# Attention walk of a graph network layer: ACT's order of source copy and exponent

## The chip, the cores and the metric

One core of a Trainium2 chip runs the whole program. The metric is the device time of one execution in microseconds.

## The reference, cut to what matters

The model has two layers, each with a graph part and a mixture of experts, over 6250 nodes of width 256 and 100000 edges sorted by destination. The change lies in the graph part of the second layer, an attention over edges with 4 heads of 64:

```python
h = (x @ W).reshape(N, H, C)
a_src = einsum('nhc,hc->nh', h, att_src)
a_dst = einsum('nhc,hc->nh', h, att_dst)
e = leaky_relu(a_src[src] + a_dst[dst], negative_slope=0.2)
m = segment_max(e, dst)
p = exp(e - m[dst])
denom = segment_sum(p, dst)
out = relu(segment_sum(p / denom[dst] * h[src], dst) + bias)
```

## The kernel before, in words

`program` runs the stages one after the other: a plan of the edges' walk, the aggregation walk of the first layer, its convolution, a mixture, the projection, the maxima of the logits, the attention walk (`attend`), its finish, and the second mixture. Each stage writes every engine's instruction stream by hand, with semaphores between the engines.

The attention walk goes over the edges in 440 steps. A group is 2 x 128 edges; there are 391 groups, and a step is a group seen against one tile of 128 destination nodes, so a group that spans two tiles takes two steps. For each step s:

- POOL gathers the projected rows of the sources by indirect DMAs, 128 rows each, two a group, into a ring of 8 groups (`rows`, L458). Every row carries 256 values and 4 source logits. SP passes on each landing (`landed`, L2237) and each buffer that has become free (`freed`, L2241).
- DVE builds the one-hot matrix of the edges' destinations (`one_hot`, L2280).
- PE turns it (`turn`, L2351), and ACT copies the turned matrix from PSUM (`copy_turned`, L2255).
- PE multiplies it with the table of the tile's destination logits and maxima (`spread`, L2342, result `ps_logit`).
- ACT copies the source logits out of the gathered rows (`bring_source`, L2262). It reads two numbers of the step from a table into registers first (value loads, L380 and L383), and waits for the rows to have landed and for `source_added` of two steps before, since `source` has two buffers.
- DVE adds them to `ps_logit` (`add_source`, L2288), bends (`bend`, L2294) and subtracts the maximum (`subtract_maximum`, L2300, which signals `z_ready`).
- ACT takes the exponent (`exponent`, L2269), and DVE multiplies the rows with it (`weigh`, L2308).
- PE multiplies the one-hot matrix with the weighted rows (`product`, L2359), and DVE adds the result to the tile's sums (`add`, L2322).

The engines are kept apart by a software pipeline. `steps(eng, lags, stages)` writes pass i of an engine as a row of stages, each for step i minus its lag, in the order of the two tuples. Eight passes are written out at the head, the others stand in a loop of eight passes a turn, and the last few are written out behind it. The lags and orders are: PE spread 2, turn 1, product 5; DVE one_hot 0, find_tile 6, add_source 3, add 6, bend 3, weigh 4, subtract_maximum 3; ACT copy_turned 1, exponent 3, bring_source 2. An engine takes its instructions strictly in this order. The spread of step s also waits for `z_ready` of step s-2, whose PSUM buffer it writes over.

Of the kernel before, what the change touches and what calls it, by code (L numbers as in the profile page):

```python
# [574 lines left out]
def after(eng, sem, value):  # L575

    if not isinstance(value, int) or value > 0:
        eng.wait_ge(sem, value)
# [1599 lines left out]
def attend(nc, a):  # L2178
# [3 lines left out]
    with Stage(nc, "att") as st:  # L2182
# [25 lines left out]
        def steps(eng, lags, stages):  # L2208


            end = max(lags)

            def run(t, u):
                i = t * RING + u
                for lag, stage in zip(lags, stages):
                    if isinstance(i, int) and not 0 <= i - lag < STEPS:
                        continue
                    stage(i - lag, (u - lag) % RING, t - (lag > u))

            for u in range(RING):  # L2220
                run(0, u)
            with eng.Fori(1, STEPS // RING) as t:
                for u in range(RING):
                    run(t, u)
            for u in range(end):
                run(STEPS // RING, u)

        @block.sync
        def _(sp):
            picks.bring_first(sp)  # L2230
            tables.load(sp)
            sp.wait_ge(tables.loaded, tables.count)

            def pass_on(g, u):
                picks.bring_next(sp, g, u)
                sp.wait_ge(rows_in[u % RING], landed_by(g, u % RING))
                sp.sem_inc(landed, 1)  # L2237
                if not isinstance(g, int) or g >= RING // 2:
                    done = tables.steps_until_done(sp, g - RING // 2)
                    sp.wait_ge(rows_weighted, done)  # L2240
                    sp.sem_inc(freed, 1)  # L2241

            each_group(sp, pass_on, 2 * RING)
# [5 lines left out]
        @block.scalar  # L2249
        def _(act):  # L2250
            def copy_turned(s, u, ring):
                act.wait_ge(turned, s + 1)

                after(act, logit_ready, s - 1)
                act.activation(hot_turned[:, u % 2, :, :], ps_hot[u % 2][:, :, :], ACT.Copy).then_inc(turned_copied, 1)  # L2255

            def bring_source(s, u, ring):
                place = tables.place_of(act, s)
                needed = tables.groups_needed(act, s)
                act.wait_ge(landed, needed)  # L2260
                after(act, source_added, s - 1)
                act.activation(source[:, u % 2, :, :], rows[:, ds(place, 1), :, D:W1H].rearrange("p o g h -> p (o g) h"),  # L2262
                               ACT.Copy).then_inc(source_brought, 1)

            def exponent(s, u, ring):
                act.wait_ge(z_ready, s + 1)

                after(act, product_ready, s + 1 - WRING)
                act.activation(weighted[:, u % WRING, :, D:W1H], z[:, u % 2, :, :], ACT.Exp).then_inc(p_ready, 1)  # L2269

            act.wait_ge(tables.loaded, tables.count)
            steps(act, (1, 3, 2), (copy_turned, exponent, bring_source))

        @block.vector
        def _(dve):
# [197 lines left out]
```

## Time and profile before

| | us |
|---|---|
| median of 3 runs | 4909.5 (4908.38 to 4910.15) |
| the profiled execution, its own time | 4903.62 |
| its span, first to last instruction | 4901.8 |
| PE busy in the span | 3541.1 (72%) |
| DVE busy | 2715.5 (55%) |
| ACT busy | 1507.5 (31%) |
| POOL busy | 2514.8 (51%) |
| granted TensorE clock, mean | 0.701 |

The table gives shares of the whole span, which holds stages of quite different kinds. PE is TensorE's matmuls, PEld its weight loads, DVE VectorE, ACT ScalarE, POOL GpSimd, SP SyncE. A row of the timeline gives an instruction's start and duration, and in brackets how long the engine had idled before it and what ended that. "issue" means that nothing in the profile ended it: the engine's sequencer was at work, with a value load for example.

### The profile page before, as it was taken

To read this page: it belongs to the slowest core of one execution; us is meant where nothing else is said; L and a number is where in the kernel's file an instruction comes from. 1 tells how busy PE (TensorE), PEld (TensorE's weight loads), DVE (VectorE), ACT (ScalarE), POOL (GpSimd) and SP (SyncE) were. 2 spreads that over 40 slices of the span, in tenths; PEclk is the share of its full clock that TensorE was granted. 3 is DMA by queue.
4 is the path that set the end of the run, shared out by engine and by line. 5 is a ranking of instruction groups with operands and counts; after the bars stand their busy time and mean duration, and the time that the engine had idled before them with its cause. 6 is when DMAs were issued, how large, how long until landed. Compare 5 with 4: busy or idle time off the path is not lost. (4 is left out here: it accounts for less than half of the span.)

```text
span 4901.8 us, 86838 instructions
## 1 busy us (share of the span) xinstructions
PE 3541.1 (72%) x15317; PEld 2695.0 (55%) x15318; DVE 2715.5 (55%) x7981; ACT 1507.5 (31%) x3632; POOL 2514.8 (51%) x2504
## 2 busy tenths in 40 slices
PE   3766666669996569836770788888888888846583
PEld 1434344447775459835660566666666666626583
DVE  5333333338887745478992544444444444468455
ACT  1333333335553346522220122222222222212362
POOL 4777777745453533306775444444444444415442
PEclk6777777779997679969995555555555555555797
DMA  5333333330001333241000222222222222212446
GB/s 178 104 105 105 105 105 105 104 104 10 14 14 29 106 103 98 75 148 24 3 3 15 70 64 63 64 65 64 63 66 64 63 66 63 65 34 100 121 125 202
DMA packets 260085, 377.75 MB, mean 77 GB/s; under 512 B 94738, under 2 KB 194343, under 8 KB 259756
## 3 DMA queue, kind: packets, MB, share of 16 engines
q0 software_dynamic: 105312, 262.64, 18.8%
q1 hardware_dynamic: 144092, 112.44, 8.1%
q10 hardware_dynamic: 10608, 1.88, 0.3%
q8 instruction: 24, 0.39, 0.0%
q14 instruction: 49, 0.40, 0.0%
HBM read 295.16 MB, written 81.08 MB: 77 GB/s over the span
## 5 line engine op out<-in xcount | busy, mean ns | idle before, releaser
L458 POOL DMA_INDIRECT att_rows<-projected,att_picked x782 | 781.3, 999 | 845.4 <-SPq L2241 626.3
L563 PE MATMUL agg_part<-agg_rows,agg_hot 128*128 x1760 | 679.6, 526 | 322.6 <-ACT agg_rows L513 140.0
L2359 PE MATMUL att_part<-att_weighted,att_hot 128*128 128x260 f32 x1760 | 906.0, 670 | 1.9 <-DVE att_weighted L2308 1.9
L458 POOL DMA_INDIRECT agg_rows<-normed,agg_picked x782 | 744.3, 952 | 282.5 <-issue 213.0
L563 PEld LDWEIGHTS agg_part<-agg_rows,agg_hot 128*128 128x128 f32 x1760 | 399.7, 251 | 602.0 <-issue 550.9
L2342 PEld LDWEIGHTS att_ps_logit<-att_table,att_hot_turned 128*128 128x128 f32 x1760 | 408.0, 322 | 525.6 <-issue 525.6
L2342 PE MATMUL att_ps_logit<-att_table,att_hot_turned 128*128 x1760 | 444.4, 358 | 207.0 <-DVE att_z L2300 205.2
L2359 PEld LDWEIGHTS att_part<-att_weighted,att_hot 128*128 128x128 f32 x1760 | 516.4, 323 | 88.6 <-DVE att_weighted L2308 3.8
L513 ACT ACTIVATE agg_rows<-agg_rows,agg_group_weight 128x256 f32<-128x256 f32 x782 | 355.0, 501 | 666.6 <-DMA agg_rows<-normed,agg_picked 666.6
L535 DVE TENSOR_TENSOR sums<-sums,agg_part 128x257 f32 x440 | 186.5, 424 | 630.0 <-PE agg_part L563 628.0
L2288 DVE TENSOR_TENSOR att_z<-att_source,att_ps_logit 128x8 f32<-128x8 f32 x440 | 71.4, 162 | 639.0 <-ACT att_source L2262 635.8
L1492 POOL DMA_INDIRECT results<-mix_experts_result,mix_experts_result_id x220 | 213.4, 970 | 373.9 <-DVE mix_experts_result L1584 340.1
L2308 DVE TENSOR_TENSOR att_weighted<-att_rows,att_weighted 128x512 f32<-128x512 f32 x440 | 304.4, 692 | 176.5 <-issue 176.5
L1991 POOL DMA_INDIRECT maxima_got<-source_logit,maxima_picked x266 | 277.6, 1044 | 88.2 <-issue 76.8
L2269 ACT ACTIVATE att_weighted<-att_z 128x8 f32<-128x8 f32 x440 | 91.8, 209 | 732.6 <-DVE att_z L2300 732.6
L2351 PE MATMUL att_ps_hot<-att_ident,att_hot 128*128 128x128 f32 x880 | 217.3, 348 | 102.0 <-DVE att_hot L2280 102.0
L1128 POOL DMA_INDIRECT slots<-mix_route_row_out,mix_route_slot_id x196 | 194.5, 992 | 164.3 <-DVE mix_route_slot_id L1296 108.3
L2031 PE MATMUL maxima_ps_rows<-maxima_table,maxima_row_hot_turned 128*128 128x196 f32 x1032 | 206.7, 343 | 98.3 <-ACT maxima_row_hot_turned L2014 98.3
L2262 ACT ACTIVATE att_source<-att_rows 128x8 f32 x440 | 91.7, 208 | 532.0 <-issue 421.0
L2031 PEld LDWEIGHTS maxima_ps_rows<-maxima_table,maxima_row_hot_turned 128*128 128x128 f32 x1032 | 167.9, 190 | 116.3 <-ACT maxima_row_hot_turned L2014 61.3
L771 POOL TENSOR_TENSOR conv_layer_work<-conv_layer_work,conv_shift 128x1024 f32<-128x1024 f32 x49 | 125.8, 2568 | 188.3 <-ACT conv_layer_work L734 188.3
L2322 DVE TENSOR_TENSOR attention_sums<-attention_sums,att_part 128x260 f32 x440 | 186.9, 425 | 31.5 <-PE att_part L2359 1.4
(361 smaller groups left out, 6700.4 us busy)
## 6 DMA issues: line engine op xcount, KB each, us to landing
mix_experts_rows<-slots SPq DMA_DIRECT2D x110, 258.0 KB
mix_sum_got<-results SPq DMA_DIRECT2D x28, 896.0 KB
agg_rows<-normed,agg_picked POOLq DMA_INDIRECT x782, 2.8
att_rows<-projected,att_picked POOLq DMA_INDIRECT x782, 2.8
projected<-attention_sums SPq DMA_DIRECT2D x7, 910.0 KB
nodes<-x SPq DMA_DIRECT2D x7, 896.0 KB, 12.4
normed<-nodes SPq DMA_DIRECT2D x7, 896.0 KB, 5.5
conv_x_in<-x SPq DMA_DIRECT2D x49, 128.0 KB, 2.0
```

What stands on the lines that cost most here:

```text
L458: pool.indirect_dma_start(rows[:, half * U + u, g, 0:width], None, source, bass.IndirectOffsetOnAxis(picks.picked[:, at, u * GE + g:u * GE ...
L513: last = act.activation(x, x, ACT.Copy, scale=tables.weight[:, ds(g, 1), i])
L563: last_mm = pe.matmul(part[u % 2][:, :], hot[:, u % HOT, g, :], rows[:, ds(place, 1), g, :].rearrange("p o d -> p (o d)"), start=(g == 0), ...
L1128: pool.indirect_dma_start(slots, bass.IndirectOffsetOnAxis(slot_id[:, par, i:i + 1].bitcast(U32), 0), row_out[:, par, i // 2, :], None).th ...
L1492: pool.indirect_dma_start(results, bass.IndirectOffsetOnAxis(result_id[:, u, k:k + 1].bitcast(U32), 0), result[:, u % 2, k, :], None).then ...
L1991: pool.indirect_dma_start(got[:, half, c, :], None, a.logit_dram.ap(), bass.IndirectOffsetOnAxis(picked[:, half, c:c + 1].bitcast(U32), 0) ...
L2031: mm = pe.matmul(out, row_hot_turned[:, 1 - par, q, :], table[:, :, :].rearrange("p h a -> p (h a)"), start=True, stop=True)
L2308: dve.tensor_tensor(out, x, p[:, :, :, None].to_broadcast([P, GE, H, C]), ALU.mult).then_inc(rows_weighted, 1)
L2322: dve.tensor_tensor(total, total, part[u % 2][:, :], ALU.add).then_inc(added, 1)
L2342: mm = pe.matmul(ps_logit[u % 2][:, g, :], hot_turned[:, u % 2, g, :], table[:, ds(j, 1), k, :].rearrange("p o d -> p (o d)"), start=k == ...
L2351: mm = pe.transpose(ps_hot[u % 2][:, g, :], hot[:, u, g, :], ident[:, :])
L2359: mm = pe.matmul(part[u % 2][:, :], hot[:, u, g, :].bitcast(F32), weighted[:, u % WRING, g, :], start=(g == 0), stop=(g == GE - 1))
```

## The change

On ACT the source copy of the next step moves from behind the exponent to ahead of it. Lags, waits and instructions stay what they are.

```diff
             act.wait_ge(tables.loaded, tables.count)
-            steps(act, (1, 3, 2), (copy_turned, exponent, bring_source))
+            steps(act, (1, 2, 3), (copy_turned, bring_source, exponent))
```

ACT, a piece of the difference inside the walk's loop; L380 and L383 are the value loads, L2262 the source copy, L2269 the exponent, L2255 the copy of the turned matrix, and L578 and L2252 register arithmetic for the waits:

```order
 L2262 ISA
 L2262 ACTIVATE att_source<-att_rows 128x8
+L578 REGISTER_ALU
+L2269 ACTIVATE att_weighted<-att_z 128x2x4
 L2252 REGISTER_ALU
 L578 REGISTER_ALU
 L2255 ACTIVATE att_hot_turned<-att_ps_hot 128x256
-L578 REGISTER_ALU
-L2269 ACTIVATE att_weighted<-att_z 128x2x4
 L380 ISA
 L380 TENSOR_LOAD att_step_rows
```

The exponent stood between the turned copy and the value loads; now it stands behind the source copy, and the next turned copy follows it.

ACT at the end of the loop, a piece of the difference around its branch:

```order
 L2262 ISA
 L2262 ACTIVATE att_source<-att_rows 128x8
+L2269 ACTIVATE att_weighted<-att_z 128x2x4
 L2222 REGISTER_ALU
 L2222 COMPARE_AND_BRANCH
 L2255 ACTIVATE att_hot_turned<-att_ps_hot 128x256
-L2269 ACTIVATE att_weighted<-att_z 128x2x4
```

The last exponent of a turn of the loop is now ahead of the branch, and the passes behind the loop follow the same new order. The instruction streams of PE, DVE, POOL and SP are the same as before.

## Rows read from the trace of the kernel before

**Rows 1.** Windows: stretch, length, busy PE, PEld, DVE, ACT, POOL, PEclk, DMA share, GB/s
```profile
600.00:700.00 100.00, 68.27 (x180) 40.22 (x180) 34.52 (x90) 35.83 (x80) 75.92 (x80) 0.77 0.37 105
2724.50:2739.00 14.50, 12.90 (x40) 9.21 (x41) 7.32 (x26) 3.22 (x13) 11.15 (x12) 0.50 0.39 102
3600.00:3700.00 100.00, 87.36 (x273) 62.45 (x273) 47.86 (x162) 20.83 (x81) 48.18 (x49) 0.50 0.24 64
4339.50:4342.00 2.50, 1.14 (x4) 0.68 (x4) 1.77 (x5) 0.21 (x1) 0.00 (x0) 1.00 0.00 0
```

**Rows 2.** Waits of 2720 to 4345 us: total us, times, longest
```profile
ACT att_weighted L2269 <- DVE att_z L2300: 732.6, 439, 1.9
DVE att_z L2288 <- ACT att_source L2262: 635.8, 439, 1.8
...
PE att_ps_logit L2342 <- DVE att_z L2300: 205.2, 435, 1.9
```

**Rows 3.** Timeline of ACT, 3603 to 3608 us: start, duration, and idle time before with releaser
```profile
3603.23 0.21 ACT L2269 ACTIVATE att_weighted<-att_z 128x8 f32<-128x8 f32 x1 [1.76 <-DVE att_z L2300]
3604.65 0.21 ACT L2262 ACTIVATE att_source<-att_rows 128x8 f32 x1 [1.21 <-issue]
3604.80 0.38 ACT L2255 ACTIVATE att_hot_turned<-att_ps_hot 128x256 fp32r<-128x256 f32 x1
3606.86 0.21 ACT L2269 ACTIVATE att_weighted<-att_z 128x8 f32<-128x8 f32 x1 [1.68 <-DVE att_z L2300]
```

**Rows 4.** Timeline of DVE, the same stretch
```profile
3604.96 0.16 DVE L2288 TENSOR_TENSOR att_z<-att_source,att_ps_logit 128x8 f32<-128x8 f32 x1 [1.51 <-ACT att_source L2262]
...
3606.07 0.69 DVE L2308 TENSOR_TENSOR att_weighted<-att_rows,att_weighted 128x512 f32<-128x512 f32 x1 [0.39 <-issue]
3606.67 0.15 DVE L2300 TENSOR_TENSOR att_z<-att_z,att_ps_logit 128x8 f32<-128x8 f32 x1
```

**Rows 5.** Timeline of PE in the fill of the walk
```profile
2725.12 1.01 PE L2342 MATMUL att_ps_logit<-att_table,att_hot_turned 128*128 x4 [1.85 <-DVE att_z L2300]
...
2728.42 1.01 PE L2342 MATMUL att_ps_logit<-att_table,att_hot_turned 128*128 x4
...
2732.04 1.01 PE L2342 MATMUL att_ps_logit<-att_table,att_hot_turned 128*128 x4 [0.40 <-DVE att_z L2300]
...
2735.29 1.01 PE L2342 MATMUL att_ps_logit<-att_table,att_hot_turned 128*128 x4
```

**Rows 6.** Timeline of PE at the end of the walk
```profile
4334.08 1.01 PE L2342 MATMUL att_ps_logit<-att_table,att_hot_turned 128*128 x4 [0.33 <-DVE att_z L2300]
4334.95 2.08 PE L2359 MATMUL att_part<-att_weighted,att_hot 128*128 128x260 f32 x4
4337.20 2.10 PE L2359 MATMUL att_part<-att_weighted,att_hot 128*128 128x260 f32 x4 [0.17 <-DVE att_weighted L2308]
```

**Rows 7.** Timeline of PE in the middle of the walk
```profile
3603.36 1.01 PE L2342 MATMUL att_ps_logit<-att_table,att_hot_turned 128*128 x4 [0.47 <-DVE att_z L2300]
3604.23 0.49 PE L2351 MATMUL att_ps_hot<-att_ident,att_hot 128*128 128x128 f32 x2
3604.52 2.06 PE L2359 MATMUL att_part<-att_weighted,att_hot 128*128 128x260 f32 x4
3607.08 1.01 PE L2342 MATMUL att_ps_logit<-att_table,att_hot_turned 128*128 x4 [0.49 <-DVE att_z L2300]
```

**Rows 8.** The DMA queues' own waits, 2720 to 4345 us
```profile
SPq L2237 <- DMA att_rows<-projected,att_picked: 20.9, 11, 2.5
```

**Rows 9.** Timeline of PE in the aggregation walk
```profile
600.38 5.39 PE L563 MATMUL agg_part<-agg_rows,agg_hot 128*128 x12 [0.56 <-DVE sums L535]
606.32 1.13 PE L563 MATMUL agg_part<-agg_rows,agg_hot 128*128 x4 [0.54 <-issue]
```

**Rows 10.** The page, parts 5 and 6: the attention walk's gathers
```profile
L458 POOL DMA_INDIRECT att_rows<-projected,att_picked x782 | 781.3, 999 | 845.4 <-SPq L2241 626.3
...
att_rows<-projected,att_picked POOLq DMA_INDIRECT x782, 2.8
```

## The prediction

> **What bounds the kernel now.** I read the busy times by stretch first. In the attention walk no engine is full: of 100 us in its middle PE is busy 87.36, DVE 47.86, ACT 20.83 and POOL 48.18, at a granted clock of 0.50 [rows 1]. Its 440 steps run from about 2718 to 4345 us, a third of the span. So it is not an engine's own work alone that sets the pace.
>
> The table of waits for that stretch names a circle [rows 2]. ACT's exponent (L2269) waits 732.6 us for DVE's last piece of z (L2300). DVE's first piece of z (L2288) waits 635.8 us for ACT's source logits (L2262), in 439 of 440 steps. PE waits 205.2 us in 435 steps, always at the spread (L2342) and always for the same L2300. What one pass of the circle costs can be followed on the engines' own rows. On ACT the exponent starts at 3603.23, as soon as L2300 is done. Then come 1.21 us of "issue", in which ACT does nothing but its two value loads, then the source copy at 3604.65 [rows 3]. DVE starts L2288 at 3604.96, goes through sum, bend, weighing and subtraction, and ends at 3606.67 + 0.15 = 3606.82, 1.86 us later [rows 4]. ACT's next exponent starts at 3606.86. One circle is 3606.86 - 3603.23 = 3.63 us here. From the spread of 2728.42 to the last one, at 4334.08, there are 435 passes in 1605.7 us, 3.69 us each [rows 5, 6]. PE in the meantime works 1.01 (spread), 0.49 (turn) and 2.06 us (product), overlapping to 3.22 us from 3603.36 to 3606.58, then idles 0.49 us until L2300 [rows 7]. PE is the second bound, close behind the circle.
>
> **The change, part by part.**
>
> *The source copy.* For step s+1 it stood behind the exponent of step s; now it stands ahead of it. Nothing is added or removed: 440 copies of 208 ns, 440 exponents of 209 ns and two value loads a step are issued as before, and no other engine's queue changes. What goes is the edge of the circle "L2300 of step s, exponent of s, loads, source copy of s+1". The copy still waits for its rows to have landed and for the sum two steps back (its buffer), both long done at that point: SP waits for a landing only 20.9 us in 11 times [rows 8], and the sum it asks for is from the DVE pass before.
>
> *What is late next: PE.* With L2300 early, the spread follows the product at once. The trace of before has such passes in the fill. The spread of 2735.29 has no idle time before it, and starts 3.25 us after the one of 2732.04; the one of 2728.42 starts 3.30 us after the one of 2725.12 [rows 5]. The lower bound is the mean pass less its wait, 3.69 - 205.2/435 = 3.22 us. I take 3.25, the cleaner of the two gapless passes (the product of the other still waited a little for DVE in the fill). PE's own value load stays hidden. In the aggregation walk, with two such loads a step in the same kind of loop, 12 matmuls run through without a gap (600.38) [rows 9].
>
> *Do the other engines keep up with 3.25 us?* Count from a spread's start, T.
> - ACT: the turn ends at T + 0.87 + 0.49 = 1.36, the copy of the turned hot rows runs 0.38 us to about T + 1.8. The two loads take 1.2 us (1.21 behind the exponent now [rows 3]). The source copy ends at T + 3.2, the exponent at T + 3.4. That is 2.0 us of ACT's own sequence in 3.25 us. It will now idle ahead of the turned copy, for PE, about 1.2 us a pass.
> - DVE: L2288 at T + 3.3, then 1.86 us as before, so L2300 is done 1.9 us into PE's next pass. PE asks for it at 3.25 less a wake-up of 0.25 us (3606.82 to 3607.08 [rows 4, 7]), which leaves 1.1 us to spare. DVE's weighing comes 1.1 us after L2288 and needs the exponent that ended at T + 3.4: 1.0 us to spare. DVE's own sequence is 47.86 x 3.69/100 = 1.77 us busy [rows 1], plus two value loads at the 0.39 that shows ahead of L2308: 2.6 us.
> - POOL: 782 gathers busy 781.3 us, and idle 845.4 us, of which 626.3 wait for free buffers [rows 10]. The other 219.1 belong to the gathers: 1000 us in all, 2.3 us a step. The cover of 626.3 shrinks to some 430 us and is not used up.
>
> *Sum.* (3.69 - 3.25) x 435 passes = 191 us. With 3.22 it is 205, with 3.30 170 us. Against the profiled execution, 4903.6 us, this is 4712 (4699 to 4734). The median of the runs shown lies 6 us above it, so the forecast is 4718, with 4704 to 4740 from the bounds. The head and the tail of the walk, 5 passes in all, are taken at no gain.
>
> **TensorE's clock** is the one term that could break the sum. The granted clock is 0.50, the 1.2 GHz level, through the walk, though PE is busy 87 of 100 us. It is also 0.50 from 2724.5 to 2739.0, where PE is busy 12.90 of 14.50 us and where the two nearly gapless passes lie. It rises to 1.00 only at the tail, after the products of 4334.95 and 4337.20 have followed each other without spread and turn between them [rows 1, 6]. The gapless passes of the fill are the pattern that the change makes permanent, and they did not raise it, so the sum keeps 0.50.
>
> The Trainium skill (TensorE: Matmul & The Clock Gate, The HAM clock gate) says that "the default state is throttled, and activity releases the throttle"; by that a PE that no longer idles should get the full clock. The same page, under PE-mode transpose, says that transposes do not count as that activity. By the first alone the time would be that of rival 1, by both together it stays near the sum.
>
> **The rivals.**
>
> 1. *The clock rises, 4 in 100.* The product takes 1.13 us at full clock (the aggregation walk, 606.32 [rows 9]) against 2.06, so PE's pass falls by 0.93 us while it lasts, and PE stops being the bound. The aggregation walk, whose PE does such products alone, changes between the two levels and has 0.77 on average [rows 1]. At that mean, 0.93 x 0.27/0.5 = 0.50 us a pass come on top: 4718 - 218 = 4500. For it: PE goes from 87% busy to nearly all of the time. Against it: the fill.
>
> 2. *A wait is left, 4 in 100.* L2300 or the turned copy still comes a little late, because ACT's loads cost more behind the copy, or because wake-ups like that of 0.25 us add up. It takes over 1.1 us of delay to show at all. At 0.2 us left a pass the time is 4718 + 87 = 4805, at 0.1 it is 4761.
>
> 3. *The change does nothing, 4 in 100.* The fetch is ahead in the code but its own wait ends no earlier, as it would if the landed rows or the sum two steps back were last. Then it stays at 4909. The 20.9 us of SP's landing waits speak against it, and so does "issue" as what ends ACT's idle time ahead of L2262 [rows 3, 8].
>
> 4. *Slower, 4 in 100: the ring of gathered rows.* The exponent of step s now stands behind a wait for the rows of step s+1. A weighed step frees a buffer, the gather for eight groups later fills it, and its landing now gates the exponent of seven steps later, not eight. If that ring set the pace now (8 x 3.69 = 29.5 us round), it would do so with 29.5/7 = 4.22 us a pass: +0.53 x 391 groups = 207 us, 5117. It decides from a round of 7 x 3.69 = 25.8 us. The rows give 0.7 (weighing) + 5.1 (two groups, four gathers) + 2.8 (issue to landing) = 8.6 us, a third of that [rows 4, 10].
>
> **How the numbers follow.** The forecast has 84 in 100. The range goes from 4698 (the bound of 3.22 on the profiled execution's own time, 4699, with 1 us for rounding) to 4760 (0.1 us a pass left of rival 2). It leaves out rivals 1, 3, 4 and most of 2, about 15 in 100. A run of this kernel can tell 0.2% (10 us) from nothing. Faster by more: the forecast and rivals 1 and 2, 92 in 100; within it rival 3, 4 in 100; slower rival 4, 4 in 100.
>
> **What would show each step.**
> - Right: PE's wait at L2342 for L2300 falls from 205 to under 20 us; spreads stand 3.2 to 3.3 us apart; PE is busy 95 to 100 of 100 us at a granted clock of 0.50.
> - ACT's wait at L2269 for L2300 goes from 732.6 to under 50 us, and a new one of about 500 us stands at L2255 for PE's turn. L2262 keeps its 1.2 us of issue, now behind the copy.
> - DVE still waits at L2288 for L2262, about 0.9 us a pass where it was 1.45, now without harm. POOL's wait for free buffers falls to about 430 us.
> - Wrong: a granted clock above 0.50 in the walk (rival 1); PE's wait at L2342 still over 50 us (2); passes of 3.69 with ACT's L2262 waiting for SP or DVE (3); a long SP wait for landings and ACT's L2262 waiting behind SP for over a microsecond a pass (4).

## The result and the profile after

The changed kernel takes 4543.4 us (median of 3 runs, 4542.6 to 4545.8) against 4909.5. The ratio is 0.9256, 95% interval 0.9235 to 0.9277: 366 us less. The forecast was 4718, with a range of 4698 to 4760. The direction was right, the size was half of what came, and the range did not hold the time.

The window in the middle of the walk, columns as in [rows 1]:

```profile
3600.00:3700.00 100.00, 100.00 (x351) 86.49 (x351) 62.24 (x211) 24.54 (x105) 58.83 (x62) 0.50 0.31 82
```

PE is busy all of the time, at the same granted clock of 0.50. The waits of the walk, which now ends some 360 us earlier:

```profile
ACT att_hot_turned L2255 <- PE att_ps_hot L2351: 514.2, 438, 20.5
ACT att_source L2262 <- SPq L2237: 349.4, 340, 1.0
POOL att_rows L458 <- SPq L2241: 300.6, 177, 4.0
DVE att_z L2288 <- ACT att_source L2262: 259.3, 437, 1.2
...
PE att_ps_logit L2342 <- DVE att_z L2300: 1.6, 1, 1.6
...
ACT att_weighted L2269 <- DVE att_z L2300: 0.8, 1, 0.8
```

They answer to [rows 2]. The circle is gone: ACT's exponent waits 0.8 us for L2300 in place of 732.6, and PE's spread 1.6 us in place of 205.2. ACT now waits for PE's turn, 514.2 us. So PE is the bound, as forecast. But its pass isn't the 3.25 us of the forecast. PE's matmuls, as in [rows 7]:

```profile
3601.91 1.22 PE L2342 MATMUL att_ps_logit<-att_table,att_hot_turned 128*128 x4
3602.98 0.49 PE L2351 MATMUL att_ps_hot<-att_ident,att_hot 128*128 128x128 f32 x2
3603.27 2.06 PE L2359 MATMUL att_part<-att_weighted,att_hot 128*128 128x260 f32 x4
3604.77 1.22 PE L2342 MATMUL att_ps_logit<-att_table,att_hot_turned 128*128 x4
```

The spread stands 2.86 us behind the last one, and it starts 1.50 us after the start of a product that lasts 2.06 us. The two overlap. The weight loads of the same stretch show what goes ahead:

```profile
3601.84 1.20 PEld L2342 LDWEIGHTS att_ps_logit<-att_table,att_hot_turned 128*128 128x128 f32 x4
3602.98 0.31 PEld L2351 LDWEIGHTS att_ps_hot<-att_ident,att_hot 128*128 128x128 f32 x2
3603.23 1.37 PEld L2359 LDWEIGHTS att_part<-att_weighted,att_hot 128*128 128x128 f32 x4
3604.70 1.20 PEld L2342 LDWEIGHTS att_ps_logit<-att_table,att_hot_turned 128*128 128x128 f32 x4
```

The load for the spread begins at 3604.70, 0.63 us before the product's end at 3603.27 + 2.06 = 3605.33. (The profile records the starts of matmuls and works out their ends, so what follows goes by starts.) In the "gapless" pass of the fill, from which the 3.25 was taken, the load came only behind the product's end. The same rows of the kernel before:

```profile
2732.91 0.31 PEld L2351 LDWEIGHTS att_ps_hot<-att_ident,att_hot 128*128 128x128 f32 x2
2733.16 1.37 PEld L2359 LDWEIGHTS att_part<-att_weighted,att_hot 128*128 128x128 f32 x4
2735.28 0.93 PEld L2342 LDWEIGHTS att_ps_logit<-att_table,att_hot_turned 128*128 128x128 f32 x4 [0.75 <-issue]
```

From the product's first load to the spread's first it was 2735.28 - 2733.16 = 2.12 us; now it is 3604.70 - 3603.23 = 1.47 us. The spread's own slot, from its first load to the turn's first load, is longer, 1.14 against 0.88 us, because the product's last matmul still runs at its start. Together that is 0.65 - 0.26 = 0.39 us a pass, the whole of 3.25 - 2.86.

The account: 435 passes x (3.69 - 2.86) = 361 us of the 366. Of these 191 were forecast; the other 170 are 435 x 0.39.

ACT and DVE, as in [rows 3, 4]:

```profile
3603.51 0.38 ACT L2255 ACTIVATE att_hot_turned<-att_ps_hot 128x256 fp32r<-128x256 f32 x1 [1.09 <-PE att_ps_hot L2351]
3604.93 0.21 ACT L2262 ACTIVATE att_source<-att_rows 128x8 f32 x1 [1.03 <-SPq L2237]
3605.04 0.19 ACT L2269 ACTIVATE att_weighted<-att_z 128x8 f32<-128x8 f32 x1
```

```profile
3604.12 0.15 DVE L2300 TENSOR_TENSOR att_z<-att_z,att_ps_logit 128x8 f32<-128x8 f32 x1
...
3605.24 0.17 DVE L2288 TENSOR_TENSOR att_z<-att_source,att_ps_logit 128x8 f32<-128x8 f32 x1 [0.63 <-ACT att_source L2262]
```

The source copy follows the turned copy after 1.03 us of idle time in which the two loads are made, and DVE takes it up 0.31 us after its start. The table puts 349.4 us of that idle time down to SP (L2237), but the gap is the same in the mean whichever releaser is named: 349.4/340 = 1.03 us with SP, 101.2/99 = 1.02 us with "issue". It is the loads, as the third load below shows. They take 1.03 us here where they took 1.21 behind the exponent [rows 3].

### The profile page after: what moved, and what is told of

Same layout as the page of the kernel before. It is cut to its first block and busy times, and to the rows that moved or that the text cites. A ratio compares the mean times of both kernels' runs of the same rounds, so it can differ in the third digit from the quotient of the medians.

```text
span 4541.6 us, 86838 instructions
## 1 busy us (share of the span) xinstructions
PE 3391.1 (75%) x15317; PEld 2775.1 (61%) x15318; DVE 2719.4 (60%) x7981; ACT 1475.1 (32%) x3632; POOL 2482.6 (55%) x2504
## 5 line engine op out<-in xcount | busy, mean ns | idle before, releaser
L458 POOL DMA_INDIRECT att_rows<-projected,att_picked x782 | 746.9, 955 | 522.1 <-SPq L2241 300.6
L563 PE MATMUL agg_part<-agg_rows,agg_hot 128*128 x1760 | 690.0, 534 | 314.8 <-ACT agg_rows L513 151.2
L2342 PEld LDWEIGHTS att_ps_logit<-att_table,att_hot_turned 128*128 128x128 f32 x1760 | 483.2, 335 | 88.2 <-issue 4.3
L2342 PE MATMUL att_ps_logit<-att_table,att_hot_turned 128*128 x1760 | 533.6, 409 | 3.4 <-ACT att_hot_turned L2255 1.8
L2255 ACT ACTIVATE att_hot_turned<-att_ps_hot 128x256 fp32r<-128x256 f32 x440 | 168.7, 383 | 516.4 <-PE att_ps_hot L2351 514.2
L2262 ACT ACTIVATE att_source<-att_rows 128x8 f32 x440 | 91.7, 208 | 451.5 <-SPq L2237 349.4
L2288 DVE TENSOR_TENSOR att_z<-att_source,att_ps_logit 128x8 f32<-128x8 f32 x440 | 71.7, 163 | 262.5 <-ACT att_source L2262 259.3
```

Source lines behind the costliest of these rows:

```text
L458: pool.indirect_dma_start(rows[:, half * U + u, g, 0:width], None, source, bass.IndirectOffsetOnAxis(picks.picked[:, at, u * GE + g:u * GE ...
L563: last_mm = pe.matmul(part[u % 2][:, :], hot[:, u % HOT, g, :], rows[:, ds(place, 1), g, :].rearrange("p o d -> p (o d)"), start=(g == 0), ...
L2342: mm = pe.matmul(ps_logit[u % 2][:, g, :], hot_turned[:, u % 2, g, :], table[:, ds(j, 1), k, :].rearrange("p o d -> p (o d)"), start=k == ...
```

## The experiments

One theory and its rivals stood open. **Theory: PE's own pass is 2.86 us** when the waits of the spread are over before the last matmul of the product begins, and 3.25 when they end at or after its end. **Rivals**: PE has slack and something else sets 2.86; or more waits on PE cost time as such. The circle of the prediction was put to the test too. In all kernels the pass named is the mean time from one exponent to the next in the middle of the walk.

**Spread held until the product's end.** One wait more on PE in the changed kernel:

```diff
                 after(pe, z_ready, s - 1)
+                after(pe, product_ready, s - 3)
```

> The changed kernel, with one wait more: the spread of a pass also waits for the product of the pass before it to have ended, so PE can't load the spread's first weights under the product's last matmul. Theory (the pass of 2.86 us is PE's own work, short because this weight load overlaps the product's tail): the pass grows by the 0.39 us between 3.25 and 2.86 and a wake-up of up to 0.25 us, to 3.25 to 3.50 us, that is 440 x 0.39 to 0.64 more, 4715 to 4825 us. Rival (2.86 us is set elsewhere and PE has slack): no change, 4543 us.

Measured 4807.7 us (0.9788 of the kernel before, 0.9772 to 0.9804), a pass of 3.46 us. PE:

```profile
3402.09 1.01 PE L2343 MATMUL att_ps_logit<-att_table,att_hot_turned 128*128 x4 [0.25 <-PE att_part L2360]
...
3403.26 2.06 PE L2360 MATMUL att_part<-att_weighted,att_hot 128*128 128x260 f32 x4
3405.57 1.01 PE L2343 MATMUL att_ps_logit<-att_table,att_hot_turned 128*128 x4 [0.25 <-PE att_part L2360]
```

Its weight loads in the same stretch:

```profile
3405.56 0.93 PEld L2343 LDWEIGHTS att_ps_logit<-att_table,att_hot_turned 128*128 128x128 f32 x4 [0.98 <-issue]
```

The spread starts 0.25 us after the product's end at 3405.32, and the pass is 3.48 us here. Less the wake-up of 0.25 us this is 3.23 us, the length of the gapless passes that the prediction had read. The product, the turn and the spread have the durations of [rows 7]. The first weight load begins with its matmul and has 0.98 us of "issue" ahead of it. So 3.46 - 2.86 = 0.60 us a pass is lost: the wake-up of 0.25 us, and 0.35 us of overlap.

**Spread held until half of the product.** The same wait, but on the first of the product's two matmuls:

```diff
-                after(pe, product_ready, s - 3)
+                after(pe, half_done, s - 3)
...
                 for g in range(GE):
                     mm = pe.matmul(part[u % 2][:, :], hot[:, u, g, :].bitcast(F32), weighted[:, u % WRING, g, :],
                                    start=(g == 0), stop=(g == GE - 1))
+                    if g == 0:
+                        mm.then_inc(half_done, 1)
```

> As the kernel in which the spread waits for the whole product of the pass before, but it waits for the first of that product's two halves: the same wait on PE, released about 1 us earlier, while matmuls are still running. Theory (only a release that comes after the last matmul has begun costs anything): the spread's weights again load under the product's tail, 2.86 us a pass, 4543 us within 15. Rival (the wait itself, or one more semaphore on PE, cost the 0.60 us): about 4808 us.

Measured 4542.4 us (0.9255, 0.9240 to 0.9271), a pass of 2.86 us:

```profile
3399.66 1.21 PE L2344 MATMUL att_ps_logit<-att_table,att_hot_turned 128*128 x4
...
3401.03 2.06 PE L2361 MATMUL att_part<-att_weighted,att_hot 128*128 128x260 f32 x4
3402.52 1.21 PE L2344 MATMUL att_ps_logit<-att_table,att_hot_turned 128*128 x4
```

The same wait, released about a microsecond earlier (half of 2.06 us, an estimate), costs nothing. It is the moment of the release that decides, not the wait. The pair of kernels shows that the 0.39 us hang on the release. How much of them is the weight load and how much the tail of the product's last matmul was not taken apart.

**Only the loads moved.** The order of the kernel before is kept, with the source copy behind the exponent; the value loads alone go ahead of it:

```diff
+            def find_place(s, u, ring):
+                found[u] = tables.place_of(act, s), tables.groups_needed(act, s)
...
-            steps(act, (1, 3, 2), (copy_turned, exponent, bring_source))
+            steps(act, (1, 2, 3, 2), (copy_turned, find_place, exponent, bring_source))
```

> The kernel before, with the order of ACT kept (turned copy, exponent, source copy), but the two value loads of the source copy moved ahead of the exponent. Theory (what the change removed is the 1.2 us of loads between exponent and source copy): the circle falls to 3.69 - 1.2 = 2.5 us, below PE's 2.86, so the time is that of the changed kernel, 4543 us (within 15). Rival (the copy's place behind the exponent is what matters): the pass stays over 3.2 us, above 4690 us.

Measured 4550.1 us (0.9265, 0.9249 to 0.9280), a pass of 2.86 us. ACT:

```profile
3400.84 0.21 ACT L2273 ACTIVATE att_weighted<-att_z 128x8 f32<-128x8 f32 x1 [0.92 <-DVE att_z L2304]
3401.10 0.21 ACT L2266 ACTIVATE att_source<-att_rows 128x8 f32 x1
```

The source copy follows the exponent after 0.26 us, where it was 1.42 [rows 3]. So what the change took out of the circle is the time of the two loads. The copy's own place in the queue is worth nothing that shows once PE is the bound.

**A lighter spread in the order of before and of after.** In both, the low half of the logit table is left out of the spread:

```diff
-                    for k in range(2):
+                    for k in range(1):
...
```

> The kernel before, with the same low half of the table left out of the spread. Theory (the circle through exponent, loads and source copy sets 3.69 us, PE only waits for it): no change, 4909 us within 10. Rival (PE was already part of what set the pace before): up to 440 x 0.44 = 190 us less, about 4720 us.

Measured 4911.9 us (1.0000, 0.9990 to 1.0009). PE's work became less, and its wait for L2300 took that up:

```profile
3399.99 0.58 PE L2342 MATMUL att_ps_logit<-att_table,att_hot_turned 128*128 x2 [0.72 <-DVE att_z L2300]
...
3403.90 0.59 PE L2342 MATMUL att_ps_logit<-att_table,att_hot_turned 128*128 x2 [1.12 <-DVE att_z L2300]
```

PE idles 0.72 and 1.12 us where it idled 0.47 and 0.49. PE's work had no part in the pace before the change.

> The changed kernel, with the low half of the logit table left out of the spread: 2 matmuls a step in place of 4. Theory (PE bounds the walk): PE's pass falls by 2 x 0.22 = 0.44 us to 2.42, but the circle over two passes (turn, turned copy, loads, source copy, z, spread) stands at about 5.0 us, 2.5 a pass, so 2.5 us a pass and 4543 - 440 x 0.36 = 4385 us. Rival (another engine or a circle is the bound at 2.86): 4543 us.

Measured 4344.7 us (0.8840, 0.8826 to 0.8855), a pass of 2.40 us, 40 us less than the theory's figure. The time falls by 199 us when PE's spread is made lighter, where before the change nothing came of it. So PE's work is part of what sets the pace now; the next kernel tells it from a circle that only runs through PE. The 2.5 us was off, and one thing had not been reckoned with:

```profile
3400.00:3500.00 100.00, 76.59 (x334) 55.93 (x335) 73.66 (x252) 30.12 (x126) 74.26 (x75) 0.84 0.38 99
```

The granted clock, a mean over its two levels, is 0.84 in this stretch where it was 0.50. How much of the 199 us is the lighter spread and how much the clock is not taken apart. PE is no longer the bound of this kernel: from 2800 to 3900 us it waits for L2300 again, 214.7 us in 267 times.

**Source copy ahead of the turned copy too.**

```diff
-            steps(act, (1, 2, 3), (copy_turned, bring_source, exponent))
+            steps(act, (2, 1, 3), (bring_source, copy_turned, exponent))
```

> The changed kernel, with the source copy moved one place further ahead, in front of the turned copy as well, so that it no longer stands behind PE's turn. Theory (PE's own 2.86 us is the bound): no change, 4543 us within 10. Rival (the circle through turn, turned copy and source copy is the bound): faster, by up to 440 x 0.3 = 130 us.

Measured 4548.9 us (0.9255, 0.9239 to 0.9270), 2.86 us a pass: no change. So a circle through the turn, the turned copy and the source copy is not what holds the pass at 2.86 us, and PE's own work is left as the bound.

> Both edits together: the low half of the table left out of the spread, and the source copy in front of the turned copy. Theory: the circle over two passes no longer holds the turn, so PE's lighter pass shows in full, 2.42 us, 4543 - 440 x 0.44 = 4350 us. Rival (DVE or POOL are next, at 2.5 us or more): 4385 us or above, as with the light spread alone.

Measured 4346.3 us (0.8839, 0.8824 to 0.8854), the same as the light spread without this move. The forecast of 4350 was met by accident, since the other kernel was to be 35 us slower and is not. With PE this light the gathers begin to count:

```profile
SPq L2237 <- DMA att_rows<-projected,att_picked: 643.8, 362, 2.7
```

From 2800 to 3900 us SP waits for landings 643.8 us in 362 times, where in the whole walk of the kernel before it was 20.9 us in 11 times [rows 8]. In the light spread without this move it is 241.1 us in the same stretch, and that kernel takes the same time. Which of the gathers, the clock and the circle holds the pass at 2.40 us was not taken apart.

**A third value load on ACT.** Half a microsecond more ahead of the source copy, in the changed kernel:

```diff
                 needed = tables.groups_needed(act, s)
+                tables.place_of(act, s)
```

> The changed kernel, with a third value load (of the same number again) ahead of each source copy: some 0.5 us more on ACT, which idles 1.15 us a pass. Theory (behind PE's 2.86 us stands a circle over two passes: turn, turned copy, loads, source copy, z, spread two steps on, 5.47 us or 2.73 a pass): it grows to 5.97 us, 2.99 a pass, so 440 x 0.13 = 57 us more, about 4600 us. Rival (1.1 us to spare, as the prediction had it): no change, 4543 us.

Measured 4572.2 us (0.9308, 0.9292 to 0.9323), 29 us more than the changed kernel, a pass of 2.92 us:

```profile
3403.88 0.38 ACT L2255 ACTIVATE att_hot_turned<-att_ps_hot 128x256 fp32r<-128x256 f32 x1 [0.72 <-PE att_ps_hot L2352]
3405.84 0.21 ACT L2263 ACTIVATE att_source<-att_rows 128x8 f32 x1 [1.57 <-SPq L2237]
```

The gap is 1.57 us, so the load costs 0.54 us. PE's matmul row shows no idle time here either; it is again the weight loads that show the late release:

```profile
PEld att_ps_logit L2343 <- issue: 153.3, 377, 0.6
```

That is 0.41 us a pass, from 2800 to 3900 us, where it is 0.01 in the changed kernel. In this stretch DVE's L2301 (the L2300 of before) ends at 3402.22 us, and the spread's first load follows at 3402.47, 0.25 us later: the circle now releases the spread, but while the product still runs, so only part of the overlap is lost.

Two passes take 2 x 2.92 = 5.84 us; without the load the circle over two passes would take 5.30 (an estimate), against 2 x 2.86 = 5.72 of PE. So 0.42 us are to spare in two passes. The theory had the mechanism; its 5.47 us for the circle was 0.17 too long, and so 57 us were expected where 29 came. The rival, 1.1 us to spare, is refuted.

**Both halves of the table in one matmul.** Nothing is left out here. The spread writes 16 columns, DVE adds the halves into SBUF, and PE's next spread but one waits for that:

```diff
-                after(pe, z_ready, s - 1)
+                after(pe, reduced, s - 1)
                 for g in range(GE):
-                    for k in range(2):
-                        mm = pe.matmul(ps_logit[u % 2][:, g, :], hot_turned[:, u % 2, g, :],
-                                       table[:, ds(j, 1), k, :].rearrange("p o d -> p (o d)"), start=k == 0,
-                                       stop=k == 1)
+                    mm = pe.matmul(ps_logit[u % 2][:, g, :, :].rearrange("p k d -> p (k d)"),
+                                   hot_turned[:, u % 2, g, :],
+                                   table[:, ds(j, 1), :, :].rearrange("p o k d -> p (o k d)"), start=True,
+                                   stop=True)
...
+                dve.tensor_reduce(logit[:, u % 2, :, :], ps_logit[u % 2][:, :, :, :].rearrange("p g k d -> p g d k"),
+                                  AX, ALU.add).then_inc(reduced, 1)
```

> A whole kernel with nothing left out: the spread takes both halves of the table in one matmul of 16 columns (2 matmuls a step in place of 4), DVE adds the halves in one more operation into SBUF, and the next spread but one waits for that operation and no longer for the last piece of z. Theory: PE 2.42 us; DVE 2.27 us and 0.2 for the new operation, 2.5 us; the circle is cut. The pass is about 2.5 us, 4543 - 440 x 0.36 = 4385 us. Rival (the new DVE operation lengthens the path from source copy to weighing and costs what PE gains): 4543 us or more.

Measured 4486.2 us (0.9129, 0.9114 to 0.9144): 57 us better than the change alone, and 100 us short of the estimate. The pass is 2.74 us on average. DVE waits for no other engine any more, only for its own value loads, most of it ahead of the weighing:

```profile
3402.85 0.42 DVE L2281 TENSOR_TENSOR att_hot<-columns,att_step_dst 128x256 fp32r<-128x256 f32 x1
3403.18 0.18 DVE L2289 TENSOR_REDUCE att_logit<-att_ps_logit 128x16 f32<-128x32 f32 x1
...
3404.78 0.69 DVE L2315 TENSOR_TENSOR att_weighted<-att_rows,att_weighted 128x512 f32<-128x512 f32 x1 [0.70 <-issue]
...
3405.47 0.42 DVE L2281 TENSOR_TENSOR att_hot<-columns,att_step_dst 128x256 fp32r<-128x256 f32 x1
```

The busy times of its walk:

```profile
2800.00:3900.00 1100.00, 861.19 (x3213) 663.84 (x3213) 761.86 (x2814) 300.40 (x1205) 735.86 (x716) 0.73 0.33 87
```

This pass of DVE is 3405.47 - 3402.85 = 2.62 us, and PE is busy 861 of 1100 us. By these rows DVE is the bound; no run with a lighter DVE tested it. The estimate of 2.5 us lacked the weighing's value load at its new price, 0.70 us where it was 0.39.

**That load moved to the head of DVE's pass.** Once with the order of ACT as changed, once with the source copy first:

```diff
-            steps(dve, (0, 6, 3, 6, 3, 3, 4, 3),
-                  (one_hot, find_tile, add_halves, add, add_source, bend, weigh, subtract_maximum))
+            steps(dve, (0, 4, 6, 3, 6, 3, 3, 4, 3),
+                  (one_hot, find_place, find_tile, add_halves, add, add_source, bend, weigh, subtract_maximum))
```

`find_place` makes the value load, and `weigh` takes its result.

> The kernel with both halves of the table in one matmul, in which DVE has no idle time left but 0.69 us a pass behind its value load ahead of the weighing; here that load stands at the head of the pass, where DVE still has work queued. Nothing is left out. Theory (DVE's 2.61 us was that kernel's bound): DVE falls to about 2.0 us, and PE's 2.42 us is next, 4543 - 440 x 0.44 = 4350 us; less if TensorE's clock rises more than its 0.72 there, down to POOL's 2.28 us a pass, 4290 us. Rival (the exposed load moves with it): 4486 us.

> The same, and ACT's source copy in front of the turned copy. Theory: no more than 10 us off the same without it, since that circle is no bound there, about 4350 us. Rival (the circle through the turned copy holds it up): faster by 20 us or more.

Measured 4488.7 us (0.9144, 0.9129 to 0.9159) and 4489.3 us (0.9146, 0.9130 to 0.9161). The theory missed, the rival holds:

```profile
3401.70 0.42 DVE L2281 TENSOR_TENSOR att_hot<-columns,att_step_dst 128x256 fp32r<-128x256 f32 x1
3402.76 0.19 DVE L2289 TENSOR_REDUCE att_logit<-att_ps_logit 128x16 f32<-128x32 f32 x1 [0.65 <-issue]
...
3403.63 0.69 DVE L2315 TENSOR_TENSOR att_weighted<-att_rows,att_weighted 128x512 f32<-128x512 f32 x1
```

The weighing has no gap any more, but the reduction behind the two loads has one of 0.65 us. Two loads in a row behind a one-hot of 0.42 us are not hidden by it. In the kernel above one load stood there, and it nearly was: 22.4 us in all are exposed ahead of the reduction from 2800 to 3900 us. The loads cost DVE about the same in these two orders. These are the first kernel's rows; the second has the same time, so the circle through the turned copy plays no part here.

## Why the prediction was wrong

*The circle sets 3.69 us a pass, and the change opens it.* Right. A lighter PE did nothing before the change, and the loads alone, moved ahead, give the whole gain.

*PE is next.* Right: 100 of 100 us busy after the change. A lighter spread, with the higher clock that came with it, now saves 199 us, and taking the turn out of ACT's path saves nothing.

*PE's pass is 3.25 us.* This is the step that failed. "The spread follows the product at once" was read as "starts when it ends". It starts before: the pass is 2.86 us. The lower bound failed with it, since "the mean pass less its wait" takes off only the idle time of the matmul row and keeps the overlap that the late release prevents. The two kernels with a wait on the product show it: 3.46 us with the release at the end, 2.86 us with it about a microsecond earlier.

The trace of before told of it in two places. The wait table has a row for the weight loads of the spread:

```profile
PEld att_ps_logit L2342 <- issue: 524.8, 439, 2.0
```

That is 1.20 us in every pass of before, and still 0.75 us in the pass that I took for gapless. After the change the row is:

```profile
PEld att_ps_logit L2342 <- issue: 4.3, 5, 1.8
```

And in the fill both "gapless" passes were still released late. For the spread of 2735.29 it was:

```profile
2734.99 0.15 DVE L2300 TENSOR_TENSOR att_z<-att_z,att_ps_logit 128x8 f32<-128x8 f32 x1
```

It ends at 2735.14, when the product's last matmul is already under way, and the spread's first load follows at 2735.28. A matmul row without idle time is no proof that the engine was at its own pace. The aggregation walk's row of 12 matmuls [rows 9] would not have shown it: its groups of four take 2.08 us at the granted clock of 0.50 and start 1.99 and 1.97 us apart, so they overlap by a tenth of a microsecond only, with 0.63 and 0.61 us of "issue" ahead of each next group's first weight load. What else makes 5.39 us short of 3 x 2.08 is the clock, 0.57 on average over that row.

The Trainium skill (TensorE: Matmul & The Clock Gate, Step-by-step: what each phase is for) says that the next tile's weights load while this tile's matmul runs. The runs agree, with 0.35 to 0.39 us a pass lost where this is prevented; here it happened only where the waits ahead of that load had ended in time.

*PE's own value load is hidden.* Right: 4.3 us of issue in the whole walk.

*The other engines keep up, with 1.1 us to spare.* Right that they do. The 1.1 us fitted the pass of 3.25 us: against the circle's 5.30 us it would have left 2 x 3.25 - 5.30 = 1.20. At 2.86 us a pass it is 0.42, as the third load shows. The loads ahead of the source copy keep 1.03 us and not 1.2, and the table names SP for most of them. DVE waits for the source copy 259.3 us, 0.59 a pass and not 0.9, and POOL's wait for buffers fell to 300.6 us and not 430, both because the pass is shorter.

*The clock stays at 0.50.* Right for this change; rival 1 did not come. PE was busy for all of the time, and the clock did not rise. By the sentence "activity releases the throttle" of the Trainium skill (TensorE: Matmul & The Clock Gate, The HAM clock gate) alone it should have, so here the measured 0.50 decides. The kernels with a lighter spread are the other side: see the last section.

*The ring of rows (rival 4)* did not come near: SP's landing waits are 42.0 us in the whole walk.

The range missed at its lower end, which came from the same reading of the matmul row: 3.22 us a pass was taken as the least possible, and 2.86 came.

## What to carry to other kernels

When a wait ahead of TensorE goes away, more than the idle time of the matmul row can be won, here 0.83 us a pass where the row showed 0.47. Look at the weight loads' own row: an "issue" gap there, here 1.20 us, can hold overlap that an earlier release gives back. A pass without idle time is the engine's own pace only if its releases were early too, so take the pace from a stretch where nothing was waited for, or test it with a wait that is moved by one matmul. A value load in a step has a price: 0.54 us for one more on ACT, 0.39 to 0.70 us exposed for one on DVE. Put it where the engine waits anyway, as the loads on ACT now stand; on DVE, which waited for no other engine, moving one behind queued work of 0.42 us won nothing.

## What the runs showed of the hardware

- PE was busy in 100 of every 100 us from 2800 to 3900 us, at a granted clock of 0.50. With half of the spread's matmuls left out it was busy 77 of 100 us from 3400 to 3500 us, and the clock was 0.84. The kernel with both halves in one matmul had 0.73 from 2800 to 3900 us. But the kernel of the old order with half of the spread's matmuls left out, the same matmuls a pass at 3.69 us in place of 2.40, stayed at 0.50 with nearly the same busy time:

```profile
3400.00:3500.00 100.00, 75.52 (x217) 50.62 (x217) 48.09 (x163) 20.38 (x82) 48.06 (x48) 0.50 0.24 64
```

What decides between the two was not tried.
- A wait of PE on its own last matmul costs 0.25 us from that matmul's end by the profile, beside the lost overlap of 0.35 us.
- The wait table names SP for most of ACT's idle time ahead of the source copy (349.4 us), while the gap stayed 1.02 to 1.03 us with either name. A third load made it 1.57 us. A releaser that comes last is not the cause where loads stand between.
